# Prefix tiles of a linear-attention kernel taken in twelve pairs instead of six groups of four, with the state update one pair later and the weight conversion dealt out anew

## The diff under test

The prefix loop runs over twelve pairs of tiles, and one more turn. In turn p it does the layer norm, the transposes and the four weight passes of pair p, then the 16 head products of pair p-1, and then converts 14 expert tiles. A pass loads the same 4 MB as before and uses it for two token tiles, not four. Keys and values sit in one of two halves of s_kvst by the pair's parity. The transposes use PSUM banks 4 and 5, the matmuls banks 0 to 3, the heads banks 6 and 7. The conversion of the attention weights issues its DMAs on ACT's queue, where it was SP's. The layer norm's small tiles get two buffers.

```diff
-        t.inc(sync.dma_start(out=s_wqcf[:, par * 3 * C:(par + 1) * 3 * C],
+        t.inc(scal.dma_start(out=s_wqcf[:, par * 3 * C:(par + 1) * 3 * C],
...
-    for g in range(6):
-        for pt4 in range(4):
-            pt = g * 4 + pt4
+    NPP = 12
+    for p in range(NPP + 1):
+        if p < NPP:
+            for j in range(2):
+                pt = 2 * p + j
...
-            pfx_lnT_pe, _ = emit_transposes(par, pt4)
-        emit_ffn_conv(28)
+                emit_transposes(par, (p % 2) * 2 + j, banks=(4, 5))
+            for cg in range(4):
...
+                for hf in range(2):
+                    t.wait(sync, pe, wcg_user[0])
...
+                    t.inc(sync.dma_start(out=dst, in_=src), dWp[hf], 16)
...
             for i in range(NCH):
-                for pt4 in range(4):
+                    for j in range(2):
...
+                t.wait(scal, pe, kv_mm_ev[p])
...
+                for j in range(2):
+                    base = (p % 2) * 2 * 4096 + j * 4096 + cg * KB
+                    t.inc(scal.copy(s_kvst[:, base:base + 512], pbank(2 * j, 512)), av)
+                    t.inc(scal.copy(s_kvst[:, base + 512:base + KB], pbank(2 * j + 1, 512)), av)
...
+        if p >= 1:
+            pm = p - 1
+            t.wait(ten, av, kv_evac_ev[(pm, 3)])
+            for h in range(H):
+                par2 = h % 2
+                t.wait(scal, av, t.count[av])
+                t.inc(scal.activation(s_rs[:, 0:2], s_ptsc[:, pm * 2:pm * 2 + 2], AF.Exp,
+                                      scale=s_negs[:, h:h + 1]), av)
...
+                for j in range(2):
...
+                    t.inc(scal.activation(dstsl, s_kvst[:, kb + h * P: kb + (h + 1) * P],
+                                          AF.Identity, scale=s_rs[:, j:j + 1]), av)
...
-        emit_ffn_conv(2)
+            emit_ffn_conv(14)
```

More of the change, by code:

```diff
@@ L128, in build_program @@
     s_wgf = s_scr32.ap()[:, P:2 * P]
[L129 to L132, removed]
+    s_stat = nxt("s_stat", [P, 48], F32)
+    s_aggr = nxt("s_aggr", [P, 4], F32)
+    s_rstd = nxt("s_rstd", [P, 2], F32)
+    s_nmr = nxt("s_nmr", [P, 2], F32)
     s_eps = nxt("s_eps", [P, 1], F32)
@@ L264, in build_program @@
         if i >= 2:
-            t.wait(sync, dv, wq_cvt[i - 2])
-        t.inc(sync.dma_start(out=s_wqcf[:, par * 3 * C:(par + 1) * 3 * C],
+            t.wait(scal, dv, wq_cvt[i - 2])
+        t.inc(scal.dma_start(out=s_wqcf[:, par * 3 * C:(par + 1) * 3 * C],
                              in_=d_wqkv[i * P:(i + 1) * P, :]), dQp[par], 16)
@@ L273, in build_program @@
         wq_cvt[i] = t.count[dv]
-        t.wait(sync, dv, wq_cvt[i])
-        t.inc(sync.dma_start(out=d_wqkvb[i * P:(i + 1) * P, :],
+        t.wait(scal, dv, wq_cvt[i])
+        t.inc(scal.dma_start(out=d_wqkvb[i * P:(i + 1) * P, :],
                              in_=s_wqcb[:, par * 3 * C:(par + 1) * 3 * C]), dQs[par], 16)
@@ L310, in emit_ln_tile @@
     def emit_ln_tile(xsl, par, prev_pe_gate):
+        stt = s_stat[:, par * 24:par * 24 + 24]
+        agg = s_aggr[:, par * 2:par * 2 + 2]
+        rst = s_rstd[:, par:par + 1]
+        nmr = s_nmr[:, par:par + 1]
         for g in range(4):
-            t.inc(vec.bn_stats(s_stat[:, 6 * g:6 * g + 6], xsl[:, 512 * g:512 * (g + 1)]), dv)
+            t.inc(vec.bn_stats(stt[:, 6 * g:6 * g + 6], xsl[:, 512 * g:512 * (g + 1)]), dv)
         t.wait(vec, dv, t.count[dv])
-        t.inc(vec.bn_aggr(s_aggr[:], s_stat[:]), dv)
+        t.inc(vec.bn_aggr(agg, stt), dv)
         e_ag = t.count[dv]
         t.wait(scal, dv, e_ag)
-        t.inc(scal.activation(s_rstd[:], s_aggr[:, 1:2], AF.Sqrt, bias=s_eps[:]), av)
+        t.inc(scal.activation(rst, agg[:, 1:2], AF.Sqrt, bias=s_eps[:]), av)
         t.wait(vec, av, t.count[av])
-        t.inc(vec.reciprocal(s_rstd[:], s_rstd[:]), dv)
+        t.inc(vec.reciprocal(rst, rst), dv)
         t.wait(vec, dv, t.count[dv])
-        t.inc(vec.tensor_scalar(s_nmr[:], s_aggr[:, 0:1], s_rstd[:], -1.0, ALU.mult, ALU.mult), dv)
+        t.inc(vec.tensor_scalar(nmr, agg[:, 0:1], rst, -1.0, ALU.mult, ALU.mult), dv)
         e_nmr = t.count[dv]
@@ L326, in emit_ln_tile @@
         t.inc(scal.activation(s_lntile[:, par * C:(par + 1) * C], xsl, AF.Identity,
-                              bias=s_nmr[:], scale=s_rstd[:]), av)
+                              bias=nmr, scale=rst), av)
         return t.count[dv], t.count[av]
@@ L345, in build_program @@
     e_s0_ms = t.count[dv]
-    wcg_user = {}
+    NPP = 12
+    wcg_user = {0: 0}
     wcg_ld = {}
     ub_dv = {}
-    e_prev_u_dv = 0
+    pfx_u_mm = {}
     brow_ld = 0
+    brow_pe_gate = 0
+    kv_mm_ev = {}
+    kv_evac_ev = {}
     x_ev = {}
[L352 to L356, removed]
-    for g in range(6):
-        for pt4 in range(4):
-            pt = g * 4 + pt4
[L360 to L373, removed]
-            pfx_lnT_pe, _ = emit_transposes(par, pt4)
-        emit_ffn_conv(28)
[L376 to L401, removed]
-                for pt4 in range(4):
[L403 to L456, removed]
-        emit_ffn_conv(2)
@@ new lines, in build_program @@
+    for p in range(NPP + 1):
+        if p < NPP:
+            for j in range(2):
+                pt = 2 * p + j
+                par = pt % 2
+                if pt >= 2:
+                    t.wait(sync, av, ln_state["apply"].get(pt - 2, 0))
+                    t.wait(sync, dv, ln_state["stats_dv"].get(pt - 2, 0))
+                t.inc(sync.dma_start(out=s_xstr[:, par * C:(par + 1) * C],
+                                     in_=d_xp[pt * P:(pt + 1) * P, :]), dXp[par], 16)
+                x_ev[pt] = t.count[dXp[par]]
+                t.wait(vec, dXp[par], x_ev[pt])
+                if pt == 0:
+                    t.wait(vec, dv, e_s0_ms)
+                sd, ap = emit_ln_tile(s_xstr[:, par * C:(par + 1) * C], par,
+                                      kv_mm_ev.get(p - 2, 0))
+                ln_state["stats_dv"][pt] = sd
+                ln_state["apply"][pt] = ap
+                emit_transposes(par, (p % 2) * 2 + j, banks=(4, 5))
+            e_lnT_av = t.count[av]
+            for cg in range(4):
+                colbase = C + cg * KB
+                t.wait(sync, dB, e_bias_st)
+                if brow_ld:
+                    t.wait(sync, pe, brow_pe_gate)
+                t.inc(sync.dma_start(out=s_bout[0:1, 0:KB],
+                                     in_=d_biasb[0:1, colbase:colbase + KB]), dR, 16)
+                brow_ld = t.count[dR]
+                for hf in range(2):
+                    t.wait(sync, pe, wcg_user[0])
+                    if p == 0 and cg == 0 and hf == 0:
+                        t.wait(sync, dQs[0], wq_st[NCH - 2])
+                        t.wait(sync, dQs[1], wq_st[NCH - 1])
+                    src = d_wqkvb[hf * KB:(hf + 1) * KB, colbase:colbase + KB].rearrange(
+                        "(c p) n -> p c n", p=P)
+                    dst = s_wcg[:, hf * 8 * KB:(hf + 1) * 8 * KB].rearrange("p (c n) -> p c n", n=KB)
+                    t.inc(sync.dma_start(out=dst, in_=src), dWp[hf], 16)
+                    wcg_ld[hf] = t.count[dWp[hf]]
+                t.wait(ten, av, e_lnT_av)
+                t.wait(ten, dWp[0], wcg_ld[0])
+                t.wait(ten, dWp[1], wcg_ld[1])
+                if (p, cg) != (0, 0):
+                    t.wait(ten, av, kv_evac_ev.get((p, cg - 1), kv_evac_ev.get((p - 1, 3), 0)))
+                for i in range(NCH):
+                    for j in range(2):
+                        lhs = s_lnT[:, i * KB + ((p % 2) * 2 + j) * P: i * KB + ((p % 2) * 2 + j + 1) * P]
+                        st_ = (i == 0)
+                        ten.matmul(pbank(2 * j, 512), lhs, s_wcg[:, i * KB:i * KB + 512],
+                                   start=st_, stop=False)
+                        ten.matmul(pbank(2 * j + 1, 512), lhs, s_wcg[:, i * KB + 512:(i + 1) * KB],
+                                   start=st_, stop=False)
+                t.wait(ten, dR, brow_ld)
+                for j in range(2):
+                    ten.matmul(pbank(2 * j, 512), s_onesb[:], s_bout[0:1, 0:512],
+                               start=False, stop=True)
+                    mm = ten.matmul(pbank(2 * j + 1, 512), s_onesb[:], s_bout[0:1, 512:KB],
+                                    start=False, stop=True)
+                kv_mm_ev[p] = t.inc(mm, pe)
+                brow_pe_gate = kv_mm_ev[p]
+                wcg_user[0] = kv_mm_ev[p]
+                t.wait(scal, pe, kv_mm_ev[p])
+                if p >= 2:
+                    t.wait(scal, pe, pfx_u_mm.get(("last", p - 2), 0))
+                for j in range(2):
+                    base = (p % 2) * 2 * 4096 + j * 4096 + cg * KB
+                    t.inc(scal.copy(s_kvst[:, base:base + 512], pbank(2 * j, 512)), av)
+                    t.inc(scal.copy(s_kvst[:, base + 512:base + KB], pbank(2 * j + 1, 512)), av)
+                kv_evac_ev[(p, cg)] = t.count[av]
+        if p >= 1:
[6 more added lines that the diff above has]
```

(49 more changed lines are left out.)

## The program it belongs to

```python
def lightning_attn(q, k, v, slopes, block=BLOCK):
    ...
    def body(S, xs):
        qb, kb, vb = xs
        scores = jnp.einsum('bhid,bhjd->bhij', qb, kb) * intra_decay[None]
        o_intra = jnp.einsum('bhij,bhjd->bhid', scores, vb)
        o_inter = jnp.einsum('bhid,bhde->bhie', qb * q_decay[None, :, :, None], S)
        S_new = blk_decay[None, :, None, None] * S + jnp.einsum('bhjd,bhje->bhde', kb * k_decay[None, :, :, None], vb)
        return (S_new, o_intra + o_inter)
...
x = x + _L0_attn_ref(_layernorm(x, axis=-1), L0_attn_Wqkv, L0_attn_bqkv, L0_attn_Wout, L0_attn_bout, L0_attn_slopes)
x = x + _L0_ffn_ref(_layernorm(x, axis=-1), L0_ffn_w_gate, L0_ffn_wi_0, L0_ffn_wi_1, L0_ffn_wo)
```

## Where the time went without the edit

| what | before |
|---|---|
| times of two runs | 6456.31 and 6812.2 us |
| profiled execution: its time, its span | 6449.21 us, 6448.1 us |
| spans of the 8 cores | 6398.5 to 6448.1 us |
| PE, DVE, ACT busy | 47%, 14%, 14% of the span |
| the chain that ended last, by engine | PE 42%, DMA 29%, ACT 10%, DVE 10% |
| its largest entry | the load of the expert weights for conversion (s_cvf), 19% |
| loads into s_wcg | 60 of 2 MB, median 12.2 us to landing |
| loads for the conversion | 192 of 1 MB, median 5.9 us to landing |

### One profiled run, no edit

The page is one execution under the profiler, slowest core; times in us unless marked ns, Lnnn a source line. Parts: engine busy times, 40 slices in busy tenths (PEclk is TensorE's granted clock), DMA queues, the critical chain, the costliest instruction groups (busy, mean ns, idle before and its releaser), DMA issues.

```text
span 6448.1 us, 39892 instructions; the slowest of 8 cores (6398.5 to 6448.1 us)
## 1 busy us (share of the span) xinstructions
PE 3058.9 (47%) x13620; PEld 1335.4 (21%) x13620; DVE 888.9 (14%) x1577; ACT 879.8 (14%) x2498; POOL 0.2 (0%) x4
## 2 busy tenths in 40 slices
PE   0003063063063152142527771444448888888887
PEld 0001021021021021021213330221113333333333
DVE  1111101101101101101010002331111111111111
ACT  1001012021021021021051001442120000000000
POOL 0000000000000000000000000000000000000000
PEclk9999575575575575565758885556769999999999
DMA  6664524514524425425211114002333111111111
GB/s 197 256 205 168 207 88 150 201 73 170 189 79 175 169 90 177 156 92 192 108 66 43 46 44 167 1 1 95 121 126 116 66 64 60 59 66 66 61 60 76
DMA packets 181570, 732.71 MB, mean 114 GB/s; under 512 B 13144, under 2 KB 13401, under 8 KB 142460
## 3 DMA queue, kind: packets, MB, share of 16 engines
q10 hardware_dynamic: 73728, 369.13, 16.6%
q1 hardware_dynamic: 107648, 361.03, 15.7%
HBM read 579.10 MB, written 151.01 MB: 113 GB/s over the span
## 4 chain that ended last, share of the span: by engine, by line
PE 42%; DMA 29%; ACT 10%; DVE 10%; issue 7%; ACTq 1%; SPq 0%; DVEq 0%
DMA s_cvf<-wffn_im 19%; PE pb L405 4%; PE pb L407 4%; PE pb L949 4%; DVE s_cvb L298 4%; PE pb L951 4%; DMA s_wqcf<-wqkv 3%; PE pb L905 3%; PE pb L906 3%; PE pb L907 3%; PE pb L908 3%; DMA s_wcg<-wqkvb 3%; PE pb L517 3%; PE pb L519 3%; PE pb L336 2%
## 5 line engine op out<-in xcount | busy, mean ns | idle before, releaser
L405 PE MATMUL pb<-s_wcg,s_lnT 128*128 128x512 bf16 x1536 | 613.6, 399 | 1295.8 <-ACT s_kvst L424 1123.9
L407 PE MATMUL pb<-s_wcg,s_lnT 128*128 128x512 bf16 x1536 | 611.6, 398 | 0.0
L336 PE MATMUL pb<-s_ident,s_lntile 128*128 128x128 bf16 x512 | 134.8, 263 | 970.9 <-ACT s_lntile L326 728.1
L949 PE MATMUL pb<-s_wo,s_inter 128*128 128x512 bf16 x1024 | 395.9, 387 | 238.2 <-DVE s_out L964 208.5
L405 PEld LDWEIGHTS pb<-s_wcg,s_lnT 128*128 128x128 bf16 x1536 | 156.5, 102 | 1504.3 <-issue 1341.3
L298 DVE CAST s_cvb<-s_cvf 128x2048 bf16<-128x2048 f32 x192 | 235.6, 1227 | 1398.7 <-DMA s_cvf<-wffn_im 1398.7
L905 PE MATMUL pb<-s_lnT,s_wi 128*128 128x512 bf16 x1024 | 388.5, 379 | 26.6 <-DMA s_wi<-wall 14.5
L951 PE MATMUL pb<-s_wo,s_inter 128*128 128x512 bf16 x1024 | 395.8, 386 | 0.0
L907 PE MATMUL pb<-s_lnT,s_wi 128*128 128x512 bf16 x1024 | 388.6, 379 | 0.0
L906 PE MATMUL pb<-s_lnT,s_wi 128*128 128x512 bf16 x1024 | 388.6, 379 | 0.0
L908 PE MATMUL pb<-s_lnT,s_wi 128*128 128x512 bf16 x1024 | 388.4, 379 | 0.0
(11 more groups left out here) (129 smaller groups left out, 2862.4 us busy)
## 6 DMA issues: line engine op xcount, KB each, us to landing
s_cvf<-wffn_im ACTq DMA_DIRECT2D x192, 1024.0 KB, 5.9
s_wcg<-wqkvb SPq DMA_DIRECT2D x60, 2048.0 KB, 12.2
wall<-s_cvb ACTq DMA_DIRECT2D x192, 512.0 KB, 2.9
s_wi<-wall ACTq DMA_DIRECT2D x128, 512.0 KB, 4.3
s_wqcf<-wqkv SPq DMA_DIRECT2D x16, 3072.0 KB, 14.4
s_wostr<-woutb SPq DMA_DIRECT2D x64, 512.0 KB, 3.3
s_wo<-wall SPq DMA_DIRECT2D x16, 2048.0 KB, 8.1
wqkvb<-s_wqcb SPq DMA_DIRECT2D x16, 1536.0 KB, 6.0
```

The source lines that it names most:

```text
L336: t.inc(ten.transpose(pbankb(bk, P), s_lntile[:, par * C + ch * P: par * C + (ch + 1) * P], s_ident[:]), pe)
L405: ten.matmul(pbank(2 * pt4, 512), lhs, s_wcg[:, i * KB:i * KB + 512], start=st_, stop=False)
L407: ten.matmul(pbank(2 * pt4 + 1, 512), lhs, s_wcg[:, i * KB + 512:(i + 1) * KB], start=st_, stop=False)
L949: ten.matmul(pbank(ybanks[0], 512), lhs, wosl[:, hc * KB: hc * KB + 512], start=st_, stop=sp)
```

## Expected

The prediction took the prefix to bound the change, about 470 us for each of six groups with little overlap. Its terms, +570, +90, -30 and +15, were summed to +640 on 6450, giving 7090 us, range 6940 to 7260.

## Measured

Slower: a run takes 8.8% more time than it did.

| what | before | after |
|---|---|---|
| median of all runs, us | 6504.45 (10 runs) | 7136.45 (11 runs) |
| fastest run, us | 6448.33 | 7017.5 |
| after / before | | 1.0877, 95% interval 1.0793 to 1.096 |
| profiled span, us | 6448.1 | 7011.8 |
| prefix stage in it: first statistics of the prefix to first statistics of the core's own tokens, us | 2728.4 | 3294.4 |

The change made the kernel 8.8% slower. Both medians hold runs in which the cores of one die were held back by their clock; the ratios and the times given for the experiments leave these out. The spans differ by 563.7 us, the prefix stages by 566.0 us, so nothing outside the prefix matters.

What follows compares the result with a forecast made beforehand.

Steps and rivals of the forecast that it cites:

- The direction and the time: Whole kernel: slower by over 2% at chance 0.94, 7090 us, range 6940 to 7260.
- Passes: Prefix weight passes: a pair's four take 110 us, about 1330 over twelve pairs against some 760 before, so +570 us.
- Heads: Prefix head products: 1.25 us a head against 1.82, 20 us a pair against 29 a group; with evictions, table loads +90.
- Layer norm: Prefix layer norm: filling it twice as often costs +15 us.
- Conversion: Prefix conversion of expert tiles, 8.1 us a tile before: it meets fewer other loads, perhaps -30 us.
- Attention weights on ACT's queue: Attention weights' DMAs moved to ACT: changes little, since each tile still goes load, cast, store.
- The strongest other side: Prefix: evictions and layer norms pass the conversion, its 1350 us run under passes, near 5750 us; over 2% faster 0.03.

## Review

### Why the prediction was right

The main cause: with two token tiles in place of four, every load of 4 MB of key and value weights serves half as many matmuls, and the buffer that it fills has no second copy, so TensorE waits for it. In the prefix this wait rose from 166.3 us (12 waits) to 493.5 us (36 waits), 327 us of the 566 us that the stage grew. Not all of these 24 waits come from the pairs: with the conversion left ahead of the passes pairs wait 24 times (328.6 us), and groups with the conversion behind the heads wait 18 times (250.3 us), so pairs bring 12 or 18 of them and the conversion's place the rest. When each half of that buffer was loaded again as soon as it had been read, with the same bytes and the conversion left where it stands, the wait fell to 4.3 us and the kernel from 7011.8 to 6569.9 us, 442 us less. That is more than 327, since it also takes away the 12 waits that the kernel before had.

The second cause is where the conversion of the expert weights stands. Behind the heads it hides no pass and no load of weights. Put back before the passes, it took the changed kernel to 6792.5 us; moved behind the heads in the kernel with groups, it took that from 6448.1 to 6612.2 us. So pairs cost 344 us with the conversion in its old place and 400 us in its new one, and the conversion's move costs 164 or 219 us: the two causes add up, with 55 us more when they meet. The conversion in its old place hides one load a turn, which is twelve with pairs and six with groups, and the turn's first pass.

Point by point:

- **The direction and the time** (forecast 7090 us, range 6940 to 7260; runs 7017.5 us and up, ratio 1.0877) held. The stage and the mechanism, more loads of weights in the open and a conversion that hides no pass, were the ones named. Two readings in it were wrong without harm. It had all three visible passes of a group wait for weights; only two did (12 waits in six groups), since the second pass's weights had landed under the conversion. And it had the next pair's first load land under the conversion; it lands under the heads, which hides it as well.
- **Passes, forecast +570 us.** A pair's four passes take 108.4 us, forecast 110; the group's three visible passes took 127.1 us, forecast 127. 12 x 108.4 - 6 x 127.1 = +538 us. It is the whole loss but for 28 us. 327 us of it are the waits; the pass that ran under a group's conversion, about 30 us six times, is most of the rest.
- **Heads, forecast +90 us.** From the fourth eviction to the conversion a pair takes 22.4 us and a group took 33.3 us: 12 x 22.4 - 6 x 33.3 = +69 us. A head measured 1.23 us, forecast 1.25; what was added for evictions and table loads was put too high.
- **Layer norm, forecast +15 us.** 35.9 us a pair from the first statistics to the first pass, against 66.5 us a group: +32 us. Filling its chain twice as often costs twice what was thought.
- **Conversion, forecast -30 us.** 107.0 us for 14 tiles is 7.64 us a tile; 226.4 and 13.9 us for 30 tiles were 8.01 us. Over 168 tiles that is -62 us. This term came out at twice its forecast size. In the kernel before, the second pass's weights landed beside some of the conversion's early tiles, whose loads took 7 to 10 us where 5.9 is the median. In the changed kernel no load of weights runs beside the conversion, and the tiles of the middle turn landed in 4.8 to 6.3 us. Where a load runs beside them again, with the conversion back before the passes, 14 tiles take 113.5 us.
- Together +577 us, against 566 us measured between the two stages. The forecast of +640 was 74 us too high over the stage, by these sizes and not by a cause that was missed.
- **Attention weights on ACT's queue, forecast little change.** The prefix's first statistics start at 529.15 us after and at 530.92 us before. Each tile still goes load, cast, store, in that order. The Trainium skill states on its page "DMA: Bandwidth & Descriptors" (section "Issuing engines are not separate DMA queues") that DMAs started from different engines run on the same 16 DMA engines. The two start times agree.
- **The strongest other side** was that evictions and layer norm would get ahead of the conversion and the time would end near 5750 us. They did not: during the conversion of one turn, 106.0 us, PE was busy 0.37 us and ACT 0.56 us. ACT issues the conversion's DMAs in program order and waits for each cast, so the next pair's work stands behind it.

That the traffic itself isn't the cause is shown twice: same bytes, 442 us less; and with every second pair's loads left out (101 MB, the bytes of the kernel before), still 333 us more than that kernel.

Two things stay open. No run shows how the 122 us divide that are left over the kernel before when the halves are loaded again one by one (6569.9 against 6448.1). And no run takes back the later state update, the new PSUM banks or the doubled layer-norm tiles alone: what they cost or give is inside the terms above.

### What to carry to other kernels

When a loop over tiles is cut finer around a streamed operand, count the loads of that operand, not the flops: halving the tiles per pass doubled the loads, and with a single buffer each open load cost 13.7 us of TensorE. Before giving such a buffer a second copy, see if its halves can be released one by one: that hid 489 of 493.5 us of the wait for weights here without a byte more of SBUF, though 82 us of waiting for ScalarE to empty PSUM came in its place. The Trainium skill, page "DMA: Bandwidth & Descriptors", section "Rules for kernel authors", has the rule to issue a DMA early, compute, and wait for it late; that run, 442 us faster, agrees. A long chore that an engine works off in order hides only work that needs nothing from that engine behind the chore, here one pass whose inputs ScalarE had finished before it: look at what stands ahead of the chore and what waits behind it, not at how long it is.

### What the runs showed of the hardware that was not expected

The median that the profile gives for the weight loads, 12.2 us, hides two kinds. The two loads of 2 MB of a pass were issued some 0.45 us apart, and the first landed well before the second. For one pass of the changed kernel (the two loads' times to landing):

```profile
DMA to landing us min/median/max: 7.6/9.9/12.3
```

With each half loaded again as soon as it had been read, the loads went out 7 to 10 us apart, and one took 8.7 us (median). The listing of DMA issues of that kernel (what, queue, count, KB each, median us to landing):

```profile
s_wcg<-wqkvb SPq DMA_DIRECT2D x108, 2048.0 KB, 8.7
```

The granted clock of TensorE also followed the waits. First the second pass of a turn of the changed kernel, in two parts, behind a wait of 13.5 us; then the four passes of one turn with the halves loaded one by one:

```profile
core 5: us, PE busy (x) PEld busy (x) DVE busy (x) ACT busy (x) POOL busy (x), PEclk, DMA share, GB/s
1563.30:1567.10 3.80, 3.80 (x10) 1.32 (x11) 0.00 (x0) 0.00 (x0) 0.00 (x0) 0.52 0.00 0
1567.40:1580.00 12.60, 12.60 (x58) 5.39 (x56) 0.00 (x0) 0.00 (x0) 0.00 (x0) 1.00 0.00 0
```

```profile
core 7: us, PE busy (x) PEld busy (x) DVE busy (x) ACT busy (x) POOL busy (x), PEclk, DMA share, GB/s
1628.00:1642.70 14.70, 14.70 (x64) 6.31 (x63) 0.00 (x0) 0.00 (x0) 0.00 (x0) 0.92 0.30 105
1645.90:1660.00 14.10, 14.06 (x65) 6.31 (x66) 0.00 (x0) 0.00 (x0) 0.00 (x0) 1.00 0.71 251
1663.20:1679.00 15.80, 15.78 (x65) 6.72 (x66) 0.00 (x0) 0.00 (x0) 0.00 (x0) 0.89 0.75 238
1682.10:1697.60 15.50, 15.41 (x65) 6.64 (x66) 0.00 (x0) 0.00 (x0) 0.00 (x0) 0.91 1.00 387
```

Behind the wait of 13.5 us the pass began with some ten matmuls at 0.43 us each and a granted clock of 0.52, close to the lower level of 1.2 GHz; the rest ran at 1.00, which is 2.4 GHz. After pauses of some 2.3 us (the last three rows; 81.7 us over 35 pauses in the prefix) the passes ran at 0.89 to 1.00. The gain differs from pass to pass: over the prefix the matmuls on the two lines were busy 1286.4 us in the changed kernel and 1255.6 us with the halves loaded one by one. So a wait cost more than its own length, but by less than 1 us each (31 us over 36 waits).
